# A two-layer graph network on one core: the edges beyond 256 of six half blocks share one tile

## Chip, core and metric

The kernel runs on one core of one Trainium2 chip. Times are device microseconds of one execution. Before the change the median of three runs is 955.73 us (955.54 to 957.74). The five engines are named as the profile names them: PE is TensorE (PEld its weight loads), DVE is VectorE, ACT is ScalarE, POOL is GpSimd, SP is SyncE.

## The reference

50000 nodes with 128 features, 25000 edges sorted by destination, all fp32. Layer 0 sums normalised source rows into destinations; layer 1 sums an edge message:

```python
h = relu(layernorm(x))
x = x + ((1 + eps) * h + segment_sum(h[src], dst)) @ W + b
h = relu(layernorm(x))
msg = relu(concat[h[dst], h[src], edge_attr, u[0]] @ W1.T + b1)
agg = segment_sum(msg, dst)
x = x + relu(concat[h, agg, u[0]] @ W2.T + b2)
```

(In the reference's names col is src, row is dst, and W1's blocks 0 and 1 take h[dst] and h[src], block 2 edge_attr.)

## The kernel before

The nodes lie in 49 blocks (NB) of 1024, each of two halves of 512. Each block is one **turn**. Since edges are sorted by destination, a half's edges are a window of consecutive ones, whose start is searched on chip in a **setup** (lines 153 to 275): DVE counts with compares (before, starts, reach), tests that every half keeps within fixed limits (few, good), and writes flag_i. All engines then read flag_i and take the fast path, or a general one that handles any graph.

A half has 256 **main** edges (two tiles of 128) and up to 64 **rest** edges; the rest of both halves fills a fifth tile. So a turn has five edge tiles (TILES): c = 0 to 3 main, c = 4 rest. load_pairs brings source, destination and its fp32 form (PW) by SP's queue, two DMAs a half.

**First stage** (layer 0, about 22 to 425 us, the loops of fast_pool, fast_vector, fast_scalar and fast_tensor up to their middle). POOL gathers five tiles of x rows by source (XG, L462, three slots) and computes rel, each edge's node number in the block. DVE takes mean and variance of two rows at a time (ST, L496: four calls on own rows, three on fetched ones, four on the new x1), makes HE = max(row - mean, 0) (L535), the scales RS, RX, NMR from ACT's SD (L520 to L525), and **one-hots** OH: iota == rel, times the scale (L545; 368, 336, 368, 336 columns for the main tiles, 2 x 112 for the rest, since rest edges can only have the last 112 nodes of a half, LATE). PE sums into PSUM: own rows transposed (L708), HE x OH for five tiles (L725, L729), then times w0 (L738). ACT normalises own rows (H, L630), evicts X1T (L669) and writes layer 1's input h1 (L642), which SP stores to h1_scratch, with x1 transposed in x1t_scratch. In 32 of these turns POOL also gathers one tile of h1 rows by destination (YS, L445, 16 slots of a turn's four tiles), as far as they are stored; 32 more follow at the end of its loop.

**Second stage** (layer 1). POOL gathers five tiles of h1 rows by source (YG, L452, three slots: those of t + 3 once src_made says turn t's are used) and YS, some 2.9 a turn, evenly. SP loads the block's h1 (YD), edge_attr columns (EA, 2 x 320), x1 (XR), and the destinations of the rest edges, spread to all partitions (DB). PE in turn i does, in this order: w2 times h1 transposed (from_h1, L769), the summing M2 x OH of the turn before (L784, L789), the rest messages (three products with 128 columns, L774), the main ones (512 columns, L774), the selections of the next turn, its YG transposes, M2 = messages x w2 (five tiles, L830), and the fifth YG transpose (L835). A **selection** brings h1[dst]: for main edges YS is transposed (L754); for rest edges PE multiplies the last 128 rows of the half (YD) with a one-hot OHT that DVE makes from DB (L581, L758). ACT evicts SELT, SRCT (in RT), the messages MSGT and M2, and at the end ZR (L679). DVE transposes h1 blockwise (L604, 16 instructions), makes the five one-hots (L592), OHT for two turns ahead, and adds ZR to XR (L610), which SP stores.

The order on every engine is the order in which this code is written; waits are semaphores by name.

Of the kernel before, what the change touches and what calls it, by code (L numbers as in the profile page):

```python
# [9 lines left out]
I32 = mybir.dt.int32  # L10
# [22 lines left out]
LEAST = [0, 128, 140, 180]  # L33
MOST = [128, 320, 256, 320]
# [4 lines left out]
HALF_WINDOW = 320  # L39
MAIN, REST = 256, 64  # L40
# [4 lines left out]
OH_COLS = OH_AT[4] + 2 * LATE  # L45
OHT_COLS = 2 * REST
# [3 lines left out]
assert MOST[0] <= P <= LEAST[1] and MOST[2] <= MAIN and MOST[3] <= HALF_WINDOW <= LEAST[2] + LEAST[3]  # L50
# [5 lines left out]
C_COLS = 1158  # L56
# [4 lines left out]
def gnn_kernel(nc, x, pairs, dst, dst_last, eaT, consts, limits, iota, src_col, dst_col, dstf_col, out):  # L61
# [7 lines left out]
    with ExitStack() as ctx:  # L69
# [14 lines left out]
        iota_n = sb("iota_n", [P, SUPER])  # L84
# [6 lines left out]
        PW = sb("pair_windows", [P, NB, TILES, 4], I32)  # L91
        rel = sb("rel", [P, NB, TILES])
# [18 lines left out]
        def load_pairs(eng, t, h):  # L111
            at = window_start(eng, 2 * t + h)
            eng.dma_start(PW[:, t, 2 * h:2 * h + 2, :], pairs[bass.ds(at, MAIN), :].rearrange("(c p) w -> p c w", p=P))\
               .then_inc(pair_in[t % PAIR_SLOTS], 16)
            eng.dma_start(PW[REST * h:REST * (h + 1), t, 4, :], pairs[bass.ds(at + MAIN, REST), :])\
               .then_inc(pair_in[t % PAIR_SLOTS], 16)

        with ExitStack() as setup:
# [20 lines left out]
            eps1 = ssb("eps1", [P, 4])  # L139

# [18 lines left out]
            eps_link = sem("eps_link")  # L159
            table_loaded = sem("table_loaded")  # L160
# [17 lines left out]
            def _(act):  # L178
# [3 lines left out]
                   .then_inc(dst_in, 16)  # L182
                act.wait_ge(memsets, 1)
# [15 lines left out]
            def _(pe):  # L199
# [7 lines left out]
                                 start=True, stop=True).then_inc(before_turned, 1)  # L207
                pe.wait_ge(good_ready, 1)
# [4 lines left out]
            def _(dve):  # L213
# [42 lines left out]
                dve.wait_ge(before_ready, 1)  # L256
                nc.vector.tensor_scalar(reach[:, 0:3], before[:, 1:4], before[:, 0:1], None, ALU.subtract)\
# [5 lines left out]
                dve.wait_ge(reach_ready, 2)  # L263
                nc.vector.tensor_tensor(enough[:, :], reach[:, :], L[:, L_LEAST:L_LEAST + 4], ALU.is_ge).then_inc(tested, 1)
# [12 lines left out]
        with ExitStack() as scope:  # L277
# [7 lines left out]
            OH = fsb("OH", [P, 2, OH_COLS])  # L285
            RT = fsb("RT", [P, SUPER])
# [22 lines left out]
            SRCT = RT[:, 0:WINDOW]  # L309
# [28 lines left out]
            db_in = ring("db_in", E_SLOTS)  # L338
            xr_in = ring("xr_in", 2)
            oht_ready = sem("oht_ready")  # L340
# [27 lines left out]
            def fast_sync(sp):  # L368
# [5 lines left out]
                def load_window(t):  # L374
# [3 lines left out]
                    for h in range(2):  # L378
                        at = window_start(sp, 2 * t + h)
                        sp.dma_start(DB[:, t % E_SLOTS, h, :],  # L380
                                     dst[bass.ds(at + MAIN, REST)].rearrange("(a e) -> a e", a=1).partition_broadcast(P))\
                          .then_inc(db_in[t % E_SLOTS], 16)
                        sp.dma_start(EA[:, t % E_SLOTS, h, :], eaT[:, bass.ds(at, HALF_WINDOW)])\
                          .then_inc(ea_in[t % E_SLOTS], 16)

                def load_h1(t):
                    if t >= Y_SLOTS:
                        sp.wait_ge(sel_made, t - Y_SLOTS + 1)
# [54 lines left out]
            def fast_pool(pool):  # L443
# [6 lines left out]
                def fetch_src(t):  # L450
                    for c in range(TILES):
# [4 lines left out]

                for t in range(NB):
                    pool.wait_ge(pair_in[t % PAIR_SLOTS], 64 * (t // PAIR_SLOTS + 1))
                    if t >= G_SLOTS:
                        pool.wait_ge(he_made, t - G_SLOTS + 1)  # L460
                    for c in range(TILES):
# [3 lines left out]
                            .then_inc(g_in[t % G_SLOTS], 16)  # L465
                    nc.gpsimd.tensor_scalar(rel[:, t, :], PW[:, t, :, 2].bitcast(F32), float(t * SUPER), None,
# [27 lines left out]
            def fast_vector(dve):  # L494
# [8 lines left out]
                def stats_fetched(t):  # L503
                    dve.wait_ge(g_in[t % G_SLOTS], 16 * TILES * (t // G_SLOTS + 1))
                    for k, c in enumerate((0, 2, 3)):
# [22 lines left out]
                def fetched_h(t):  # L528
# [4 lines left out]
                    for c in range(TILES):  # L533
                        s = 8 + c if c < 4 else 13
                        last = nc.vector.tensor_scalar(HE[:, q, c, :], XG[:, t % G_SLOTS, c, :], ST[:, q, s, 1:2], 0.0,  # L535
# [3 lines left out]
                def onehots(t):  # L539
# [3 lines left out]
                    for c in range(TILES):  # L543
                        s = 8 + c if c < 4 else 13
                        last = nc.vector.tensor_scalar(onehot_of(q, c), nodes_of(c), rel[:, t, c:c + 1],  # L545
                                                       RX[:, q, s:s + 1], ALU.is_equal, ALU.mult)
                    last.then_inc(onehot, 1)

                def onehot_of(q, c):
                    if c < 4:  # L550
                        return OH[:, q, OH_AT[c]:OH_AT[c + 1]]
                    return OH[:, q, OH_AT[4]:OH_COLS].rearrange("p (h n) -> p h n", h=2)

                def nodes_of(c):
                    if c < 4:
                        return iota_n[:, NODE_RANGE[c][0]:NODE_RANGE[c][1]]
# [607 lines left out]
```

## Time and profile before

| | us |
|---|---|
| runs, median of 3 | 955.73 |
| the profiled execution's own time | 954.71 |
| its span | 952.9 |
| setup, to flag_i | 17.3 |
| last first-stage instruction of DVE ends | 425.4 |
| POOL's last gather starts | 912.8 |

A row of the timeline gives start, duration, engine with line, operation with the tiles out<-in, shapes, a count where alike neighbours are merged, and in brackets the idle time ahead of it with what ended it. Instructions of an engine overlap at their ends, so what one costs its engine is the step from its start to the next one's. A PE matrix product in fp32 shows as two records, a transpose as one. A gather (DMA_INDIRECT) on POOL's row is the writing of its descriptors; the data land later.

### The profile page before, as it was taken

To read this page: it belongs to the slowest core of one execution; us is meant where nothing else is said; L and a number is where in the kernel's file an instruction comes from. 1 tells how busy PE (TensorE), PEld (TensorE's weight loads), DVE (VectorE), ACT (ScalarE), POOL (GpSimd) and SP (SyncE) were. 2 spreads that over 40 slices of the span, in tenths; PEclk is the share of its full clock that TensorE was granted. 3 is DMA by queue.
4 is the path that set the end of the run, shared out by engine and by line. 5 is a ranking of instruction groups with operands and counts; after the bars stand their busy time and mean duration, and the time that the engine had idled before them with its cause. 6 is when DMAs were issued, how large, how long until landed. Compare 5 with 4: busy or idle time off the path is not lost.

```text
span 952.9 us, 16852 instructions
## 1 busy us (share of the span) xinstructions
PE 874.9 (92%) x4469; PEld 604.7 (63%) x4469; DVE 877.6 (92%) x2437; ACT 586.6 (62%) x1328; POOL 685.4 (72%) x743
## 2 busy tenths in 40 slices
PE   0599999999999999975999999999999999999996
PEld 0366666666666666643666666667667667667664
DVE  3699999999999999947899999999999999999994
ACT  0489999999999999981344344344344344344342
POOL 2777777777777777777777777777777777777720
PEclk9999999999999999997999999999999999999999
DMA  3569999999999999766788888888888888888864
GB/s 103 122 196 247 251 251 250 252 254 251 273 259 277 259 251 258 249 205 197 176 250 243 236 252 244 239 251 245 240 249 236 245 239 251 245 240 250 245 177 150
DMA packets 259744, 221.81 MB, mean 233 GB/s; under 512 B 66220, under 2 KB 229488, under 8 KB 259648
## 3 DMA queue, kind: packets, MB, share of 16 engines
q1 hardware_dynamic: 236464, 175.10, 62.1%
q0 software_dynamic: 22144, 45.40, 19.3%
q8 instruction: 37, 0.61, 0.3%
q14 instruction: 59, 0.48, 0.2%
q10 hardware_dynamic: 1040, 0.22, 0.1%
HBM read 143.56 MB, written 77.07 MB: 232 GB/s over the span
## 4 chain that ended last, share of the span: by engine, by line
DVE 35%; PE 30%; ACT 21%; issue 6%; DMA 2%; POOL 2%; SPq 1%; POOLq 0%; ACTq 0%; DVEq 0%
DVE H1T L604 15%; PE pw L774 9%; ACT H L642 8%; ACT H L630 7%; DVE ST L496 7%; PE ps L784 7%; PE ps L769 5%; DVE OH L545 3%; ACT X1T L669 3%; DVE XR L610 3%; PE pw L830 3%; DVE OH L592 2%; DVE HE L535 2%; POOL XG L462 2%; ACT RT L652 1%
## 5 line engine op out<-in xcount | busy, mean ns | idle before, releaser
L604 DVE STREAM_TRANSPOSE H1T<-YD 32x256 f32<-32x256 f32 x784 | 341.5, 436 | 10.1
L462 POOL DMA_INDIRECT XG<-in_x_dram,pair_windows x245 | 237.5, 969 | 89.9 <-issue 79.7
L452 POOL DMA_INDIRECT YG<-h_scratch,pair_windows x245 | 238.0, 971 | 74.7 <-issue 73.2
L445 POOL DMA_INDIRECT YS<-h_scratch,pair_windows x196 | 192.9, 984 | 55.2 <-issue 54.8
L630 ACT ACTIVATE H<-XD,NMR,RX 128x128 f32<-128x128 f32 x392 | 163.6, 516 | 2.9 <-DVE NMR L525 2.9
L679 ACT ACTIVATE H<-ps,c_cols 128x1024 f32<-128x1024 f32 x49 | 54.6, 1115 | 160.3 <-PE ps L789 160.3
L642 ACT ACTIVATE H<-pw,NMR,RX 128x128 f32<-128x128 f32 x392 | 142.3, 469 | 2.2 <-DVE NMR L525 1.3
L725 PE MATMUL ps<-OH,HE 128*128 128x368 f32 (+1 forms) x392 | 125.6, 464 | 0.0
L784 PE MATMUL ps<-OH,HE 128*128 128x368 f32 (+1 forms) x392 | 124.1, 459 | 0.7 <-ACT HE L694 0.7
L738 PE MATMUL ps<-RT,w0s 128*128 128x512 f32 x196 | 97.6, 619 | 20.2 <-ACT RT L652 19.8
L784 PEld LDWEIGHTS ps<-OH,HE 128*128 128x128 f32 x392 | 74.4, 190 | 56.4 <-issue 23.0
L769 PE MATMUL ps<-H1T,consts_sb 128*128 128x512 f32 x196 | 94.1, 603 | 9.4 <-DVE H1T L604 9.4
L545 DVE TENSOR_SCALAR OH<-iota_n,rel,RX 128x368 f32<-128x368 f32 (+2 forms) x245 | 93.1, 445 | 0.0
L725 PEld LDWEIGHTS ps<-OH,HE 128*128 128x128 f32 x392 | 71.5, 193 | 33.2 <-issue 1.3
L685 ACT ACTIVATE HE<-pw,c_cols 128x512 f32<-128x512 f32 x49 | 33.8, 691 | 91.1 <-PE pw L774 91.1
L592 DVE TENSOR_SCALAR OH<-iota_n,rel 128x368 f32<-128x368 f32 (+2 forms) x245 | 80.0, 392 | 1.6
L708 PEld LDWEIGHTS ps<-consts_sb,H 128*128 128x128 f32 x392 | 46.4, 143 | 43.7 <-issue 25.1
L496 DVE BATCH_NORM_STATS2 ST<-XD 128x6 f32<-128x256 f32 x196 | 69.0, 411 | 4.7 <-issue 4.7
L496 DVE BATCH_NORM_STATS2 ST<-pw 128x6 f32<-128x256 f32 x196 | 69.2, 412 | 4.1 <-PE pw L717 4.1
L774 PE MATMUL pw<-EA,consts_sb 128*128 128x128 f32 (+1 forms) x196 | 70.8, 443 | 0.8 <-ACT RT L697 0.8
L774 PE MATMUL pw<-SELT,consts_sb 128*128 128x128 f32 (+1 forms) x196 | 69.3, 435 | 0.0
L774 PE MATMUL pw<-RT,consts_sb 128*128 128x128 f32 x196 | 68.8, 434 | 0.0
(87 smaller groups left out, 1379.9 us busy)
## 6 DMA issues: line engine op xcount, KB each, us to landing
XD<-in_x_dram SPq DMA_DIRECT2D x49, 512.0 KB, 5.6
x1t_scratch<-X1T SPq DMA_DIRECT2D x49, 512.0 KB
h_scratch<-H SPq DMA_DIRECT2D x49, 512.0 KB
YD<-h_scratch SPq DMA_DIRECT2D x49, 512.0 KB, 5.5
XR<-x1t_scratch SPq DMA_DIRECT2D x49, 512.0 KB, 5.1
out_dram<-XR SPq DMA_DIRECT2D x49, 512.0 KB, 2.8
EA<-in_eaT_dram SPq DMA_DIRECT2D x98, 160.0 KB, 3.9
XG<-in_x_dram,pair_windows POOLq DMA_INDIRECT x245
```

Source lines behind the costliest of these rows:

```text
L445: nc.gpsimd.indirect_dma_start(out=YS[:, t % D_SLOTS, c, :], out_offset=None, in_=h1_dram[0:min(t + 2, NB) * SUPER, :], in_offset=bass.Ind ...
L452: nc.gpsimd.indirect_dma_start(out=YG[:, t % E_SLOTS, c, :], out_offset=None, in_=h1_dram, in_offset=bass.IndirectOffsetOnAxis(ap=PW[:, t, ...
L462: nc.gpsimd.indirect_dma_start(out=XG[:, t % G_SLOTS, c, :], out_offset=None, in_=x, in_offset=bass.IndirectOffsetOnAxis(ap=PW[:, t, c, 0: ...
L496: return nc.vector.bn_stats(ST[:, t % 2, 2 * k:2 * k + 2, :].rearrange("p a b -> p (a b)"), rows)
L545: last = nc.vector.tensor_scalar(onehot_of(q, c), nodes_of(c), rel[:, t, c:c + 1], RX[:, q, s:s + 1], ALU.is_equal, ALU.mult)
L604: last = nc.vector.transpose(h1t[f:f + BLOCK, :, n:n + BLOCK], h1[n:n + BLOCK, :, f:f + BLOCK])
L630: last = nc.scalar.activation(H[:, q, j, :], XD[:, t % X_SLOTS, j, :], ACT.Relu, bias=NMR[:, q, j:j + 1], scale=RX[:, q, j:j + 1])
L642: last = nc.scalar.activation(H1[:, t % S_SLOTS, j, :], ps[2 + t % 2][:, j * D:(j + 1) * D], ACT.Relu, bias=NMR[:, q, 14 + j:15 + j], scal ...
L725: nc.tensor.matmul(to[:, lo:hi], HE[:, q, c, :], OH[:, q, OH_AT[c]:OH_AT[c + 1]], start=False, stop=False, skip_group_check=True)
L769: last = nc.tensor.matmul(z[:, at], w2[0], H1T[:, t % 2, at], start=True, stop=False, skip_group_check=True)
L774: return nc.tensor.matmul(to, w, v, start=(k == 0), stop=(k == 2), skip_group_check=True)
L784: nc.tensor.matmul(z[:, lo:hi], M2[:, c * P:(c + 1) * P], OH[:, t % 2, OH_AT[c]:OH_AT[c + 1]], start=False, stop=False, skip_group_check=True)
```

## The change

The rest edges of three turns, so of six halves, share one tile of 128 **slots** (SHARE, group g = turn // 3; 17 groups). Which edge stands in which slot is worked out in the setup: over is how many edges each half has beyond 256, a small product with a table of ones gives running sums, and a compare with the slot number picks the half (rest_i: the edge's number, or E and more for an empty slot). A test (fits) that no group has more than 128 joins flag_i. POOL gathers the slots' source and destination (PR), 16 bytes each.

The rest work is then done in turns t with t % 3 == 0 alone: one XG gather by PR in the first stage (four otherwise) and one HE; one one-hot OHR of 672 columns, for the last 112 nodes of six halves; in the second stage three gathers into YR (h1 by source, h1 by destination, and edge_attr rows from a new copy that is not transposed), three transposes, three rest products, one M2. The summing with the rest tile (two products of 112 columns) stays in every turn. DB, OHT, L758 and L835 go; EA has 256 columns a half; pairs take one DMA a half. SELT is 7 x 128 columns in a rest turn and 4 x 128 else, SRCT 4 x 128.

```diff
-                        sp.dma_start(DB[:, t % E_SLOTS, h, :],
...
-                        sp.dma_start(EA[:, t % E_SLOTS, h, :], eaT[:, bass.ds(at, HALF_WINDOW)])\
+                        sp.dma_start(EA[:, t % E_SLOTS, h, :], eaT[:, bass.ds(at, MAIN)])\
...
                 def fetch_src(t):
-                    for c in range(TILES):
+                    if t % SHARE == 0:
+                        fetch_rest(t // SHARE)
+                    for c in range(4):
...
+                def fetch_rest(g):
+                    if g >= 2:
+                        pool.wait_ge(sel_made, SHARE * (g - 2) + 1)
+                    for k, (table, at) in enumerate(((h1_dram, PR[:, g, 0:1]), (h1_dram, PR[:, g, 1:2]),
+                                                     (eas, rest_i[:, g:g + 1]))):
+                        nc.gpsimd.indirect_dma_start(
+                            out=YR[:, g % 2, k, :], out_offset=None, in_=table,
+                            in_offset=bass.IndirectOffsetOnAxis(ap=at, axis=0)).then_inc(yr_in[g % 2], 16)
...
+                fetch_pairs(0)
                 for t in range(NB):
...
+                    g = t // SHARE
+                    if t % SHARE == 0:
+                        pool.wait_ge(pr_in, 16 * (g + 1))
+                        nc.gpsimd.indirect_dma_start(
+                            out=XG[:, t % G_SLOTS, 4, :], out_offset=None, in_=x,
...
+                        if g + 1 < GROUPS:
+                            fetch_pairs(g + 1)
...
-                    for k, c in enumerate((0, 2, 3)):
+                    for k, c in enumerate((0, 2, 3) if rest else (0, 2)):
...
                 def onehot_2(t):
...
-                    for c in range(TILES):
+                    if t % SHARE == 0:
+                        g = t // SHARE
+                        nc.vector.tensor_scalar(rest_onehots(g), late_nodes, rel_r[:, g:g + 1], None, ALU.is_equal)
+                    for c in range(4):
...
-                    if i + 2 < NB:
-                        onehot_t(i + 2)
...
+                        many = 7 * P if t % SHARE == 0 else 4 * P
+                        nc.scalar.copy(SELT[:, 0:many], pw[:, bank4:bank4 + many]).then_inc(sel_kept, 1)
...
+                def select(t):
+                    pe.wait_ge(ys_in[t % D_SLOTS], 64 * (t // D_SLOTS + 1))
+                    for c in range(4):
...
+                    if t % SHARE == 0:
+                        pe.wait_ge(yr_in[g % 2], 48 * (g // 2 + 1))
+                        for k in range(3):
+                            last = nc.tensor.matmul(tail[:, k * P:(k + 1) * P], YR[:, g % 2, k, :], ident,
...
-                        message(0, srcs[:, 0:P], w1[2], ea[:, :, MAIN:])
-                        message(1, srcs[:, 0:P], w1[0], SELT[:, 512:640])
-                        message(2, srcs[:, 0:P], w1[1], SRCT[:, 0:P]).then_inc(rest_made, 1)
+                        if t % SHARE == 0:
+                            for k, w in enumerate((w1[1], w1[0], w1[2])):
+                                last = message(k, srcs[:, 0:P], w, SELT[:, (4 + k) * P:(5 + k) * P])
+                            last.then_inc(rest_made, 1)
...
-                        if t >= 2:
-                            pe.wait_ge(m2_kept, t - 1)
-                        for j in range(CHUNKS):
-                            last = select(t, j)
-                        last.then_inc(sel_made, 1)
+                        if t >= 1:
+                            pe.wait_ge(sel_kept, t)
+                        select(t)
...
                         pe.wait_ge(msg_kept, i + 1)
-                        for c in range(TILES):
+                        if i >= 1:
+                            pe.wait_ge(m2_kept, i)
+                        for c in range(4 + (i % SHARE == 0)):
...
-                        pe.wait_ge(sel_kept, t + 1)
-                        nc.tensor.matmul(tail[:, 384:512], YG[:, t % E_SLOTS, 4, :], ident, is_transpose=True, start=True,
-                                         stop=True, skip_group_check=True).then_inc(src_made, 1)
```

How the order moves. PE, second stage, from the selections of a turn to its sums, before (L754 and L758 selections, L824 and L835 YG, L830 M2, L769 from_h1):

```order
L754 MATMUL pw<-consts_sb,YS 128x128 [waits m2_kept,ys_in10,oht_ready,yd_in1]
L754 MATMUL pw<-consts_sb,YS 128x128
L758 MATMUL pw<-OHT,YD 128x64
L754 MATMUL pw<-consts_sb,YS 128x128 x2
L824 MATMUL pw<-consts_sb,YG 128x128 [waits rest_kept,yg_in1]
L824 MATMUL pw<-consts_sb,YG 128x128 x3
L830 MATMUL pw<-consts_sb,HE 128x128 [waits msg_kept]
L830 MATMUL pw<-consts_sb,HE 128x128 x3
L830 MATMUL ps<-consts_sb,HE 128x128
L835 MATMUL pw<-consts_sb,YG 128x128 [waits sel_kept]
L769 MATMUL ps<-H1T,consts_sb 128x512 [waits z2_kept,h1t_made]
```

and changed, with the selections of a rest turn (L824 YS and L830 YR, L891 YG, L900 M2, L840 from_h1; lines of the changed kernel):

```order
L824 MATMUL pw<-consts_sb,YS 128x128 [waits ys_in12,sel_kept]
L824 MATMUL pw<-consts_sb,YS 128x128 x3
L830 MATMUL pw<-consts_sb,YR 128x128 [waits yr_in0]
L830 MATMUL pw<-consts_sb,YR 128x128 x2
L891 MATMUL pw<-consts_sb,YG 128x128 [waits rest_kept,yg_in0]
L891 MATMUL pw<-consts_sb,YG 128x128 x3
L900 MATMUL pw<-consts_sb,HE 128x128 [waits m2_kept,msg_kept]
L900 MATMUL pw<-consts_sb,HE 128x128 x3
L840 MATMUL ps<-H1T,consts_sb 128x512 [waits z2_kept,h1t_made]
```

The waits for YD and OHT are gone from the selections, those for sel_kept and m2_kept stand one place earlier and later, and nothing follows the M2 products. POOL, second stage, two turns before (L452 YG, L445 YS):

```order
L452 DMA YG<-h_scratch,pair_windows 128x128 [waits src_made]
L452 DMA YG<-h_scratch,pair_windows 128x128 x4
L445 DMA YS<-h_scratch,pair_windows 128x128 x3
L452 DMA YG<-h_scratch,pair_windows 128x128 [waits src_made]
L452 DMA YG<-h_scratch,pair_windows 128x128 x4
L445 DMA YS<-h_scratch,pair_windows 128x128 [waits sel_made]
L445 DMA YS<-h_scratch,pair_windows 128x128 x2
```

and changed, a rest turn and the one after it (L513 YR, L498 YG, L489 YS):

```order
L513 DMA YR<-h_scratch,pair_rests 128x128 [waits sel_made,src_made]
L513 DMA YR<-h_scratch,pair_rests 128x128
L513 DMA YR<-in_eas_dram,rest_edges 128x128
L498 DMA YG<-h_scratch,pair_windows 128x128 x4
L489 DMA YS<-h_scratch,pair_windows 128x128 x3
L498 DMA YG<-h_scratch,pair_windows 128x128 [waits src_made]
L498 DMA YG<-h_scratch,pair_windows 128x128 x3
```

The three YR gathers stand ahead of their turn's YG.

## Rows read from the trace of the kernel before

**Rows 1.** The page: busy us (share of the span) and instructions of each engine.
```profile
PE 874.9 (92%) x4469; PEld 604.7 (63%) x4469; DVE 877.6 (92%) x2437; ACT 586.6 (62%) x1328; POOL 685.4 (72%) x743
```

**Rows 2.** Busy time by windows: window, its length, busy us of the engines, granted clock.
```profile
426.00:432.00 6.00, 3.40 (x11) 2.37 (x12) 0.00 (x0) 2.98 (x8) 4.71 (x5) 0.50 0.87 244
500.00:900.00 400.00, 400.00 (x2003) 271.78 (x2001) 389.39 (x937) 161.13 (x275) 304.56 (x313) 1.00 0.84 244
```

**Rows 3.** Timeline, first stage, DVE and ACT: start us, us, engine, line, operation.
```profile
312.02 1.28 ACT L669 ACTIVATE X1T<-ps,consts_sb 128x512 f32<-128x512 f32 x2
...
312.59 0.70 ACT L669 ACTIVATE X1T<-ps,consts_sb 128x512 f32<-128x512 f32 x1
...
313.08 0.18 DVE L525 SCALAR_TENSOR_TENSOR NMR<-ST,RX 128x22 f32<-128x22 f32 x1
313.18 1.89 DVE L545 TENSOR_SCALAR OH<-iota_n,rel,RX 128x368 f32<-128x368 f32 x5
313.30 2.91 ACT L642 ACTIVATE H<-pw,NMR,RX 128x128 f32<-128x128 f32 x8
...
318.24 1.08 DVE L496 BATCH_NORM_STATS2 ST<-XG 128x6 f32<-128x256 f32 x3
...
319.83 1.27 ACT L669 ACTIVATE X1T<-ps,consts_sb 128x512 f32<-128x512 f32 x2
```

**Rows 4.** Timeline, second stage, one turn of PE.
```profile
711.36 0.40 PE L774 MATMUL pw<-EA,consts_sb 128*128 128x128 f32 x2
...
712.04 1.02 PE L774 MATMUL pw<-EA,consts_sb 128*128 128x512 f32 x2
...
714.62 0.38 PE L754 MATMUL pw<-consts_sb,YS 128*128 128x128 f32 x2
...
715.40 0.60 PE L824 MATMUL pw<-consts_sb,YG 128*128 128x128 f32 x4
...
715.84 1.06 PE L830 MATMUL pw<-consts_sb,HE 128*128 128x128 f32 x8
...
716.73 0.39 PE L830 MATMUL ps<-consts_sb,HE 128*128 128x128 f32 x2
...
716.96 0.27 PE L835 MATMUL pw<-consts_sb,YG 128*128 128x128 f32 x1
...
717.07 1.88 PE L769 MATMUL ps<-H1T,consts_sb 128*128 128x512 f32 x4
...
721.58 0.40 PE L774 MATMUL pw<-EA,consts_sb 128*128 128x128 f32 x2
```

**Rows 5.** Timeline, second stage, one turn of DVE.
```profile
709.68 1.62 DVE L592 TENSOR_SCALAR OH<-iota_n,rel 128x368 f32<-128x368 f32 x5
...
711.23 0.41 DVE L581 TENSOR_SCALAR OHT<-DB,consts_sb 128x64 f32<-128x64 f32 x2
...
711.55 1.21 DVE L610 TENSOR_TENSOR XR<-H,XR 128x1024 f32<-128x1024 f32 x1
...
712.69 7.18 DVE L604 STREAM_TRANSPOSE H1T<-YD 32x256 f32<-32x256 f32 x16
```

**Rows 6.** Timeline, POOL: its first and last gather of the second stage and one between.
```profile
432.24 0.94 POOL L452 DMA_INDIRECT YG<-h_scratch,pair_windows  x1 [0.31 <-issue]
...
709.93 0.98 POOL L445 DMA_INDIRECT YS<-h_scratch,pair_windows  x1 [0.30 <-issue]
...
912.78 0.94 POOL L445 DMA_INDIRECT YS<-h_scratch,pair_windows  x1 [0.30 <-issue]
```

**Rows 7.** Timeline, PE: the first YS transpose of the last turn.
```profile
929.38 0.38 PE L754 MATMUL pw<-consts_sb,YS 128*128 128x128 f32 x2
```

**Rows 8.** Timeline, the end of the setup on DVE.
```profile
17.18 0.15 DVE L275 TENSOR_SCALAR flag_i<-pw 1x1 int32<-1x1 f32 x1 [0.20 <-PE pw L209]
```

**Rows 9.** DMA issues: tensors, queue, operation, count, median us from issue to landing.
```profile
YS<-h_scratch,pair_windows POOLq DMA_INDIRECT x196, 4.5
```

**Rows 10.** Timeline, PE at the join of the two stages.
```profile
442.74 3.73 PE L769 MATMUL ps<-H1T,consts_sb 128*128 128x512 f32 x4 [9.44 <-DVE H1T L604]
```

More of the change, by code:

```diff
@@ L139, in gnn_kernel @@
             eps1 = ssb("eps1", [P, 4])
+            W = GROUPS * STEPS
+            S = ssb("steps_sb", [HALVES, 3, W])
+            over = ssb("over", [HALVES, P])
+            from_edge = ssb("from_edge", [HALVES, P])
+            fits = ssb("fits", [HALVES, GROUPS])
+            all_fit = ssb("all_fit", [HALVES, 1])
+            step = ssb("step", [P, GROUPS, STEPS])
+            edge = ssb("edge", [P, GROUPS])
             dst_in = sem("dst_in")
@@ L207, in _ @@
                                  start=True, stop=True).then_inc(before_turned, 1)
+                pe.wait_ge(spread_ready, 2)
+                pe.wait_ge(steps_in, 16)
+                nc.tensor.matmul(ps[0][:, 512:512 + W], over[:, :], S[:, 0, :], start=True, stop=True).then_inc(steps_made, 1)
+                nc.tensor.matmul(ps[1][:, 512:512 + W], over[:, :], S[:, 1, :], start=True, stop=False)
+                nc.tensor.matmul(ps[1][:, 512:512 + W], from_edge[:, :], S[:, 2, :], start=False, stop=True)\
+                  .then_inc(steps_made, 1)
                 pe.wait_ge(good_ready, 1)
@@ L263, in _ @@
                 dve.wait_ge(reach_ready, 2)
+                nc.vector.tensor_scalar(over[:, :], reach[:, 3:4].broadcast_to([HALVES, P]), -float(MAIN), 0.0, ALU.add,
+                                        ALU.max).then_inc(spread_ready, 1)
                 nc.vector.tensor_tensor(enough[:, :], reach[:, :], L[:, L_LEAST:L_LEAST + 4], ALU.is_ge).then_inc(tested, 1)
@@ L532, in fetched_h @@
                         dve.wait_ge(r_made, t - 1)
-                    for c in range(TILES):
+                    for c in range(4 + (t % SHARE == 0)):
                         s = 8 + c if c < 4 else 13
-                        last = nc.vector.tensor_scalar(HE[:, q, c, :], XG[:, t % G_SLOTS, c, :], ST[:, q, s, 1:2], 0.0,
+                        last = nc.vector.tensor_scalar(HE[:, q if c < 4 else t // SHARE % 2, c, :], XG[:, t % G_SLOTS, c, :], ST[:, q, s, 1:2], 0.0,
                                                        ALU.subtract, ALU.max)
@@ L1138 @@
     consts[:, C_PIDX] = _np.arange(P)
+    steps = _np.zeros((HALVES, 3, GROUPS, STEPS), f4)
+    step_const = _np.zeros((GROUPS, STEPS), f4)
+    for g in range(GROUPS):
+        halves = range(SHARE_HALVES * g, min(SHARE_HALVES * (g + 1), HALVES))
+        for j in range(STEPS):
+            steps[halves[0]:halves[0] + min(j, len(halves)), 0, g, j] = 1.0
+            if j < len(halves):
+                steps[halves[0]:halves[j], 1, g, j] -= 1.0
+                steps[halves[j], 2, g, j] += 1.0
+                step_const[g, j] += MAIN
+            else:
+                step_const[g, j] += E
+        for k in (1, 2):
+            steps[:, k, g, 1:] -= steps[:, k, g, :-1].copy()
+        step_const[g, 1:] -= step_const[g, :-1].copy()
+    consts[:, C_STEP:C_COLS] = step_const.reshape(-1)[None, :]
+    ea_rows = _np.zeros((E_PAD, D), f4)
+    ea_rows[0:E] = a["edge_attr_128"]
+    late = _np.arange(SHARE_HALVES)[:, None] * HALF + MARKS[3] + _np.arange(LATE)[None, :]
     limits = _np.zeros((SEARCH_ROWS, L_COLS), f4)
@@ L1152 @@
     laid = dict(x=x, pairs=pairs, dst=dst_f, dst_last=_np.ascontiguousarray(dst_f[SEARCH_ROW - 1::SEARCH_ROW][0:SEARCH_ROWS]),
-                eaT=ea_t, consts=consts, limits=limits, iota=_np.arange(SUPER).astype(f4), src_col=column(src_col),
+                eaT=ea_t, consts=consts, limits=limits, eas=ea_rows,
+                steps=steps.reshape(HALVES, -1), iota=_np.concatenate([_np.arange(SUPER), late.reshape(-1)]).astype(f4), src_col=column(src_col),
                 dst_col=column(dst_col), dstf_col=column(dst_f[0:E_TILES * P]))
```

187 lines of the change are left out of this document (104 added, 83 removed).

## The prediction

> **What bounds the kernel now.** I read the busy shares of the page first: PE and DVE 92% each, POOL 72%, ACT 62% [rows 1]. Shares over a kernel of two stages settle little, so next the stages. Over 400 us of the second stage the busy time by windows has PE busy all the time, DVE 97% and POOL 76% [rows 2]. Then one turn of each stage in the timeline, where start-to-start steps show what an instruction costs its engine.
>
> First stage, a turn of 7.81 us (L669 at 312.02, again at 319.83 [rows 3]). DVE runs its list without a gap. ACT almost: its two X1T evictions start 0.57 us apart, but H1 (L642) starts 0.71 us after the second, at 313.30, just as DVE's NMR ends (313.08 + 0.18). So DVE sets the turn, and ACT's own work is 7.81 - 0.14 = 7.67 us.
>
> Second stage, a turn of 10.22 us (L774 at 711.36, again at 721.58 [rows 4]). PE goes from one instruction to the next without a pause; DVE does too (1.55 + 0.32 + 1.14 + 7.18 = 10.19 us [rows 5]). POOL is the third to look at: it starts a gather every 1.28 us from 432.24 to 912.78, 377 in a row (245 YG, 132 YS: 376 steps, 480.54 us [rows 6]). Its "idle" is the 0.30 us of issue ahead of each gather, not a wait. POOL never stops, it has merely finished 16.6 us before PE uses its last tile, at 929.38 [rows 7]. That lead is what counts below.
>
> **The change, part by part.**
>
> *PE, second stage.* Two turns in three lose the rest messages (712.04 - 711.36 = 0.68), the fifth M2 product (716.96 - 716.73 = 0.23) and the late YG transpose L835 (0.11), and their selection falls from 0.78 to the 0.44 that four transposes take (L824, 715.40 to 715.84) [rows 4]: 10.22 - 0.68 - 0.23 - 0.11 - 0.34 = 8.86 us. Every third turn keeps the rest work and has seven transposes, 7 x 0.11 = 0.77, for 0.78: 10.10 us. Mean 9.27 us. The waits on sel_kept and m2_kept only change place: M2(i) now waits for the copy of the turn before, long done. Behind them stand only PE's own next products, and ACT waits for those.
>
> *DVE, second stage.* The two OHT operations go (0.32) and the fifth one-hot (1.55 / 5 = 0.31): 10.22 - 0.63 = 9.59 us. Every third turn has a 672-column one-hot instead. No row has one. From 64 columns at 0.16 (L581) to 326 on average at 0.31 (L592) the slope is 0.57 ns a column, so I take 0.51; the bounds are 0.31 and, as three full ones, 0.93 [rows 5]. Mean 9.59 + 0.51/3 = 9.76 us.
>
> *POOL, second stage.* The fifth YG gather goes, 49 of them, and 17 groups get three (both ends' h1, edge_attr): 245 - 49 + 51 = 247. With 132 YS that is 379 gathers after the first stage, two more than now. I price the new ones as 128-row gathers like any other, 1.278 us; a step is at best 1.25 (0.95 + 0.30). POOL alone needs (4 + 1 + 2.87) x 1.278 = 10.1 us a turn, more than PE's 9.27 and DVE's 9.76. So **POOL becomes the bound**, once its lead is eaten up.
>
> Here the Trainium skill would see it otherwise. By its page Perfetto Trace Analysis, section Identifying the Most-Contended Engine, occupancy names the bottleneck among Vector, Scalar and GpSimd; by that rule POOL at 76% has room and DVE at 97% is the next bound, and the sum would be that of the first rival below, about 929 us. The row of steps without pauses decides against it.
>
> What slows a gather are DVE's operations: 0.98 us beside a one-hot (709.93) and 0.94 beside transposes (912.78) [rows 6]. The wide one-hot replaces narrower ones, so I add nothing for it. The Trainium skill, SBUF — State Buffer, Who interferes with whom, has tensor_scalar in a two-port mode block descriptor writing for the whole instruction; priced so, 17 wide ones of 0.51 us would add 8.7 us. The row shows 0.04, not a whole instruction.
>
> *ACT and SyncE, second stage.* ACT's rest copies go in two turns of three, and its SELT copy has 896 columns for 640 in the third; at 40% busy [rows 2] that hides. SyncE loses two DB transfers a turn and 64 of 320 EA columns; its next YD goes out earlier. The new wait of a rest fetch, for a selection six turns back, is met long before. All at nothing; without the cover of ACT's idle time the wider SELT would cost half of X1T's 0.57 us step [rows 3] in 17 turns, 5 us.
>
> *First stage.* DVE loses a fetched one-hot (at most 1.89 / 5 = 0.38), a statistics operation (1.08 / 3 = 0.36) and an HE each non-rest turn [rows 3]. In the wide turn (0.51 for 0.38) it keeps the other two savings, since fetched rows are handled one turn later; so every DVE turn falls below 7.67 and ACT sets it, at 0.14 us less. ACT's list is untouched, so nothing more is won. Only turns before POOL's last first-stage gather count, since 32 YS of 1.25 us then follow in series: with the ramp some 38, 38 x 0.14 = 5.3 us. POOL itself has 4 + 1/3 + 1/3 gathers a turn there for 5.
>
> *Setup.* Eight short DVE operations, each waiting for the one before or for PE, now stand ahead of flag_i. A step there costs 0.15 to 0.25 us (flag_i: 0.20 waited, 0.15 run [rows 8]): +2.0. The first pair gather stands in front of the first XG, +1.25, of which the 3-slot ring gives back most: +2.5 together, bounds +1 and +4. The longer iota row and the new table load beside searches that already wait elsewhere: nothing; without that cover 1 us.
>
> *The wide selection at the join.* Select(0) now waits for three more gathers, 3 x 1.25 = 3.75 us after 432.24, plus 4.5 us to land [rows 9]: 440.5. PE now waits 9.44 us for H1T, until 442.74 [rows 10], which DVE delayed by waiting for DB; that wait goes and this one takes its place. No gain, no loss on PE; POOL does not wait for it.
>
> **The sum.** POOL's first YG or YR gather starts at 432.24 - 5.3 + 2.5 = 429.4. 378 steps of 1.278 = 483.1 later the last YS starts: 912.5. It lands 4.5 us later [rows 9], 917.0. From that transpose to the end is the same work as from 929.38 to 952.9 now: 23.5 us. Span 940.5. So the gain is the lead of 16.6 less 4.5 of landing plus 0.3: 12.4 us. The profiled execution took 954.71 us for a span of 952.9, so 942.3; its time is 1.0 below the median of the runs, 955.73, against which the change is measured: **943 us**. About 0.3% (2.9 us) is what a measurement of this kernel tells from no change.
>
> **Rivals.**
>
> *POOL's lead holds and DVE is the bound* (0.10). If gathers come at 1.25 or below and the first-stage saving is larger, the second stage runs at 9.76: 46 x (10.22 - 9.76) = 21, first stage 2.8, and some 3 of the 9.44 us of the H1T wait at the join: 929 us. Against it: 378 x 0.028 = 10.6 us is the most that a step of 1.25 brings, which is 932.
>
> *POOL's step grows* (0.07). At 1.32 us, 378 x 0.042 = 16 us more: 958, no change or worse. For it: PE and DVE ask for more per microsecond. Against it: SyncE's transfers shrink (no DB, EA 256 columns for 320), and DVE's blocking operations are fewer.
>
> *The clock falls* (0.05), slower. A rest turn asks POOL for 7 + 3 gathers, 12.8 us, the others for about 7, 8.9 us; once the lead is gone PE stands still for up to 4 us every third turn. After such a stop, at the join, the granted clock was 0.50 from 426 to 432 [rows 2]; that is 1.2 GHz. At half clock PE's turn is 18.5, so with a share h of the time there it is 9.27 / (1 - h/2): from h = 0.19 on, PE is slower than today's 10.22. At 0.30 it is 10.9, 49 x 0.7 = 34 us on top of the forecast: 977 us. Against it: shorter waits in every first-stage turn leave the clock at 1.00, and where POOL sets the pace PE has 0.8 us a turn to spare.
>
> *The fast path is not taken* (under 0.01): a group of six halves with over 128 edges beyond 256. 25000 edges on 98 halves are 255 each, spread about 16, so six exceed by some 40 in all. The general path would take many times as long.
>
> **How the numbers follow.** POOL as the bound, 0.77. Its own bounds: step 1.25 or 1.30 (-10.6, +8.3), setup and first stage +-3, half clock in the tail after a last stop, up to +3: 931 to 952. The range 930 to 952 takes in the lower rival's edge and leaves the two slow ones out. Faster by over 0.3% (below 952.8): 0.77 + 0.10, of which 0.01 goes, and a part of the growing step: 0.87. Within 0.3%: 0.06. Slower: 0.07.
>
> **What would show it.** Right: POOL gathers at 1.28 us to the end, the last YS near 912, and PE idle ahead of L824/L830 or L891 with a DMA of YS, YR or YG as the releaser, mostly in rest turns and only in the later part; PE turns near 9.8 early, 10.1 late; first-stage turns of 7.67 with no ACT wait for NMR; flag_i near 19 us. Wrong: DVE without a gap to the end (first rival), gathers of 1.32, or a granted clock of 0.5 away from the join. The forecast falls with the step of a gather, or if POOL's first gather moves by more than 3 us.

## The result and the profile after

The changed kernel takes 954.58 us (median, 950.77 to 957.97) against 956.81 us (954.91 to 959.58) for the kernel before, run beside it: a ratio of 0.9972, 95% interval 0.9963 to 0.9982. It is faster by 0.3%, at the edge of what this measurement can tell from no change. The forecast of 943.0 us and its range, 930 to 952 us, missed it. The profiled execution has a span of 953.0 us where 940.5 was worked out.

The page of the changed kernel: busy time of each engine, then the chain of waits that ended last, by engine and by line.

```profile
PE 842.2 (88%) x4025; PEld 563.3 (59%) x4025; DVE 845.8 (89%) x2221; ACT 559.1 (59%) x1264; POOL 693.7 (73%) x747
...
ACT 33%; POOL 33%; issue 14%; PE 12%; DMA 4%; DVE 0%; POOLq 0%; ACTq 0%
```

PE lost 33 us of work and DVE 32 us against [rows 1], yet the span is the same: the work that was taken out left idle time behind. The chain has no DVE in it, but POOL with its share of "issue". Busy time by windows (window, its length, busy us of PE, PEld, DVE, ACT and POOL, granted clock, DMA share, GB/s) says the same: PE stood still for 26 of 400 us where [rows 2] had it busy all the time, and the clock stayed at its upper level, 2.4 GHz; the lower one shows at the join, as before.

```profile
426.00:432.00 6.00, 0.00 (x0) 0.00 (x0) 4.15 (x12) 0.00 (x0) 4.78 (x5) 0.50 0.96 241
500.00:900.00 400.00, 373.57 (x1633) 235.47 (x1632) 379.04 (x841) 143.02 (x223) 307.36 (x305) 1.00 0.75 232
```

What PE waited for between 440 and 925 us (total, times, longest): gathers, YG above all.

```profile
PE pw L891 <- DMA YG<-h_scratch,pair_windows: 23.3, 20, 2.5
PE pw L830 <- DMA YR<-in_eas_dram,rest_edges: 3.0, 3, 1.1
PE pw L824 <- DMA YS<-h_scratch,pair_windows: 2.0, 1, 2.0
```

And POOL never stops, as in [rows 6]. Its first and last gather of the second stage in the timeline, and the first transpose of the last turn on PE, which answers to [rows 7]:

```profile
425.95 1.06 POOL L513 DMA_INDIRECT YR<-h_scratch,pair_rests  x1 [0.30 <-issue]
...
923.80 0.94 POOL L489 DMA_INDIRECT YS<-h_scratch,pair_windows  x1 [0.30 <-issue]
```
```profile
926.80 0.72 PE L824 MATMUL pw<-consts_sb,YS 128*128 128x128 f32 x4 [3.35 <-DMA YS<-h_scratch,pair_windows]
```

There were 379 gathers as forecast, but 378 steps took 497.85 us: **1.317 us a step** where the prediction had carried over 1.278. POOL is the bound, and its step has grown. The groups of POOL between 425 and 925 us (count, busy us, mean ns, idle time before) show where: the idle time ahead of a gather is still 0.30 us each, and the gather itself takes longer, 1008 ns for a YG where the kernel before had 971 (245 of them, 433 to 915 us).

```profile
L498 POOL DMA_INDIRECT YG<-h_scratch,pair_windows x196 | 197.5, 1008 | 59.7 <-issue 58.5 <-PE pw L891 1.2
L489 POOL DMA_INDIRECT YS<-h_scratch,pair_windows x133 | 131.2, 986 | 40.5 <-issue 39.6 <-PE pw L824 0.6 <-PE pw L830 0.3
L513 POOL DMA_INDIRECT YR<-h_scratch,pair_rests x34 | 36.8, 1082 | 10.6 <-issue 9.4 <-PE pw L891 1.2
L513 POOL DMA_INDIRECT YR<-in_eas_dram,rest_edges x17 | 18.8, 1107 | 5.2 <-issue 5.2
```

Means hide how it comes about. Three stretches of POOL's timeline, and DVE's closing add (L681, L610 before) in the same stretches:

```profile
617.03 1.46 POOL L498 DMA_INDIRECT YG<-h_scratch,pair_windows  x1 [0.30 <-issue]
...
627.57 1.14 POOL L498 DMA_INDIRECT YG<-h_scratch,pair_windows  x1 [0.30 <-issue]
...
636.70 1.80 POOL L513 DMA_INDIRECT YR<-in_eas_dram,rest_edges  x1 [0.30 <-issue]
```
```profile
616.46 1.21 DVE L681 TENSOR_TENSOR XR<-H,XR 128x1024 f32<-128x1024 f32 x1
...
626.67 1.21 DVE L681 TENSOR_TENSOR XR<-H,XR 128x1024 f32<-128x1024 f32 x1
...
636.47 1.21 DVE L681 TENSOR_TENSOR XR<-H,XR 128x1024 f32<-128x1024 f32 x1
```

These gathers start 0.57, 0.90 and 0.23 us after an add, take 1.46, 1.14 and 1.80 us, and all end 0.82 us after it does (618.49 against 617.67, 628.71 against 627.88, 638.50 against 637.68). Beside transposes a gather takes 0.94. Of the 49 adds of the changed kernel 32 hold a gather so, at a mean of 1.62 us, 0.68 too long: 21.6 us in sum, of the 25.2 that the 379 gathers take above 0.945 us each. (The expectations below say 22.9: that counts every gather that overlaps an add.) The kernel before had it too. There 43 adds held a gather, but for 0.20 us each, 8.7 us in sum: POOL and DVE both turned in 10.22 us, and in most turns one gather started 0.34 us ahead of the add, which costs nothing, and the next 0.91 us into it. This row of the kernel before, beside the add at 711.55 of [rows 5], is the one that should have been read:

```profile
712.47 1.11 POOL L445 DMA_INDIRECT YS<-h_scratch,pair_windows  x1 [0.30 <-issue]
```

So the theory: **the closing add, whose two inputs both lie in SBUF, holds a gather that starts during it until it ends**, and the change moved the gathers to a worse place in it. The rivals: the wide one-hot holds the gathers (B); the three new gathers of a group are dearer in themselves (C); any DVE operation of that length holds one, wherever its inputs lie (D).

### The profile page after: what moved, and what is told of

It is laid out like the page before. It is cut to its first block, busy times and chain, and to the rows that moved or that the text cites. A ratio compares the mean times of both kernels' runs of the same rounds, so it can differ in the third digit from the quotient of the medians.

```text
span 953.0 us, 15071 instructions
## 1 busy us (share of the span) xinstructions
PE 842.2 (88%) x4025; PEld 563.3 (59%) x4025; DVE 845.8 (89%) x2221; ACT 559.1 (59%) x1264; POOL 693.7 (73%) x747
## 4 chain that ended last, share of the span: by engine, by line
ACT 33%; POOL 33%; issue 14%; PE 12%; DMA 4%; DVE 0%; POOLq 0%; ACTq 0%
POOL YG L498 16%; ACT H L711 15%; ACT H L699 11%; POOL YS L489 10%; POOL YR L513 5%; ACT RT L721 3%; PE pw L845 3%; PE ps L855 3%; ACT SD L730 2%; DMA YG<-h_scratch,pair_windows 2%; ACT X1T L738 2%; PE ps L840 2%; POOL XG L523 2%; PE pw L900 1%; DMA YR<-in_eas_dram,rest_edges 1%
## 5 line engine op out<-in xcount | busy, mean ns | idle before, releaser
L675 DVE STREAM_TRANSPOSE H1T<-YD 32x256 f32<-32x256 f32 x784 | 341.7, 436 | 37.0 <-PE ps L840 24.6
L523 POOL DMA_INDIRECT XG<-in_x_dram,pair_windows x196 | 192.4, 982 | 71.6 <-issue 53.0
L498 POOL DMA_INDIRECT YG<-h_scratch,pair_windows x196 | 197.5, 1008 | 59.7 <-issue 58.5
L489 POOL DMA_INDIRECT YS<-h_scratch,pair_windows x196 | 193.9, 989 | 55.3 <-issue 53.7
L699 ACT ACTIVATE H<-XD,NMR,RX 128x128 f32<-128x128 f32 x392 | 175.6, 640 | 2.5 <-DVE NMR L598 2.5
L711 ACT ACTIVATE H<-pw,NMR,RX 128x128 f32<-128x128 f32 x392 | 147.7, 595 | 0.9 <-DVE NMR L598 0.9
L840 PE MATMUL ps<-H1T,consts_sb 128*128 128x512 f32 x196 | 94.3, 604 | 0.0
L621 DVE TENSOR_SCALAR OH<-iota_n,rel,RX 128x368 f32<-128x368 f32 x196 | 79.9, 468 | 0.0
L681 DVE TENSOR_TENSOR XR<-H,XR 128x1024 f32<-128x1024 f32 x49 | 59.3, 1211 | 16.8 <-ACT H L748 16.8
L663 DVE TENSOR_SCALAR OH<-iota_n,rel 128x368 f32<-128x368 f32 x196 | 68.4, 410 | 2.7 <-PE ps L859 1.7
L738 ACT ACTIVATE X1T<-ps,consts_sb 128x512 f32<-128x512 f32 x98 | 68.5, 814 | 1.2 <-PE ps L811 1.1
L781 PE MATMUL ps<-consts_sb,H 128*128 128x128 f32 x392 | 52.0, 276 | 17.6 <-ACT H L699 17.6
```

The source lines that it names most:

```text
L489: nc.gpsimd.indirect_dma_start(out=YS[:, t % D_SLOTS, c, :], out_offset=None, in_=h1_dram[0:min(t + 2, NB) * SUPER, :], in_offset=bass.Ind ...
L498: nc.gpsimd.indirect_dma_start(out=YG[:, t % E_SLOTS, c, :], out_offset=None, in_=h1_dram, in_offset=bass.IndirectOffsetOnAxis(ap=PW[:, t, ...
L523: nc.gpsimd.indirect_dma_start(out=XG[:, t % G_SLOTS, c, :], out_offset=None, in_=x, in_offset=bass.IndirectOffsetOnAxis(ap=PW[:, t, c, 0: ...
L675: last = nc.vector.transpose(h1t[f:f + BLOCK, :, n:n + BLOCK], h1[n:n + BLOCK, :, f:f + BLOCK])
L699: last = nc.scalar.activation(H[:, q, j, :], XD[:, t % X_SLOTS, j, :], ACT.Relu, bias=NMR[:, q, j:j + 1], scale=RX[:, q, j:j + 1])
L711: last = nc.scalar.activation(H1[:, t % S_SLOTS, j, :], ps[2 + t % 2][:, j * D:(j + 1) * D], ACT.Relu, bias=NMR[:, q, 14 + j:15 + j], scal ...
```

## The experiments

**The add with one input in PSUM (e1).**

```diff
-nc.vector.tensor_tensor(XR[:, t % 2, :], ZR[:, t % 2, :], XR[:, t % 2, :], ALU.add)
+nc.vector.tensor_tensor(XR[:, t % 2, :].rearrange("p (h n) -> p h n", h=2),
+                        ps[0][:, HALF:].unsqueeze(1).broadcast_to([P, 2, HALF]),
+                        XR[:, t % 2, :].rearrange("p (h n) -> p h n", h=2), ALU.add)
```

> The closing add of the second stage (DVE, 1024 columns, 1.21 us) reads XR from SBUF and, in place of relu(z), 512 columns of PSUM twice over that the first stage left behind; the relu term is so missing from the output. All else is the changed kernel. Theory (a gather that meets this add is held until it ends, because both of the add's inputs lie in SBUF): the add's 22.9 us of holding vanish, POOL's mean step in the second stage falls from 1.317 to 1.25-1.26 us, its last gather starts near 901 instead of 923.8, and the time falls to 930-935 us, where PE's mean turn of 9.27 takes over. Rival B (the wide one-hot holds the gathers) and rival C (the three new gathers of a group are dearer in themselves): the step stays at 1.31 and the time at 953-956. Rival D (any DVE operation of that length holds a gather, wherever its inputs lie): the step stays at 1.31, too.

Measured: 932.39 us, ratio 0.9746 (0.9725 to 0.9766). The step is 1.258 us (426.25 to 901.68), and 923.80 - 901.68 = 22.1 us have gone from POOL's row. The groups of POOL, 430 to 930 us, have all four kinds at 0.95 us, the new ones too, so C falls with B and D:

```profile
L498 POOL DMA_INDIRECT YG<-h_scratch,pair_windows x196 | 186.6, 952 | 59.7 <-issue 59.1 <-PE pw L893 0.6
L489 POOL DMA_INDIRECT YS<-h_scratch,pair_windows x132 | 125.8, 953 | 40.2 <-issue 39.9 <-PE pw L832 0.3
L513 POOL DMA_INDIRECT YR<-h_scratch,pair_rests x32 | 30.5, 953 | 9.9 <-issue 9.4 <-PE pw L893 0.5
L513 POOL DMA_INDIRECT YR<-in_eas_dram,rest_edges x16 | 15.2, 950 | 4.9 <-issue 4.9
```

The add is no shorter, and a gather that starts 0.23 us into it takes 0.95 us, not 1.80. From this run's timeline, POOL and DVE:

```profile
744.66 0.95 POOL L513 DMA_INDIRECT YR<-h_scratch,pair_rests  x1 [0.30 <-issue]
...
744.43 1.20 DVE L681 TENSOR_TENSOR XR<-ps,XR 128x1024 f32<-128x1024 f32 x1
```

Gathers meet the adds at the same places as in the changed kernel (0.22, 0.57 and 0.90 us into them), and none of them is held. What sets the end now is DVE, with 46% of the chain of waits that ended last, and POOL has 6%: DVE is busy for 195.1 of the 200 us from 500 to 700, with adds 9.84 us apart on average.

**Without the wide one-hot (e2).**

```diff
-if t % SHARE == 0:
-    g = t // SHARE
-    nc.vector.tensor_scalar(rest_onehots(g), late_nodes, rel_r[:, g:g + 1], None, ALU.is_equal)
```

> The wide one-hot of the second stage (672 columns, one per three turns) is left out; the sums use the first stage's, which carry the scale, so the shared edges are weighted wrongly. Theory: only 12 gathers overlapped it, with 1.8 us in sum, so the step goes from 1.317 to about 1.312 and the time stays at 950-955 us. Rival B (the wide one-hot is what lengthened the step by 0.039): the step falls to about 1.28 and the time to 938-942 us.

Measured: 956.36 us, ratio 1.0000 (0.9984 to 1.0017); the step is 1.310 us. B is out: without the wide one-hot the step is 0.007 us shorter, where B had 0.037. The time is 1.4 us above the 950 to 955 expected.

**One gather fewer in each group (e3).**

```diff
-for k, (table, at) in enumerate(((h1_dram, PR[:, g, 0:1]), (h1_dram, PR[:, g, 1:2]),
-                                 (eas, rest_i[:, g:g + 1]))):
+for k, (table, at) in enumerate(((h1_dram, PR[:, g, 0:1]), (h1_dram, PR[:, g, 1:2]))):
...
-pe.wait_ge(yr_in[g % 2], 48 * (g // 2 + 1))
+pe.wait_ge(yr_in[g % 2], 32 * (g // 2 + 1))
...
+nc.vector.memset(YR[:, :, 2, :], 0.0)
```

> One of the three gathers that a group of three turns makes in the second stage is left out (the edge features of the shared tile, 17 gathers in all; zeros stand in their place). If POOL's row of gathers is what ends the kernel, 17 x 1.317 = 22 us go: the last gather starts near 901 and the time is 930-935 us, the floor being PE's mean turn. If PE or DVE were the bound of the changed kernel, the time stays at 953-956 us. Rival C (this gather is much dearer than the others): the fall would be over 22 us on POOL's row, with the mean step of the rest under 1.29; by the theory the step of the rest stays within 1.29-1.33.

Measured: 935.60 us, ratio 0.9772 (0.9752 to 0.9792). POOL's row does end the kernel: 17 gathers fewer, and the last one starts 16.8 us earlier, at 906.96. Of the 5.6 us missing to 17 steps of 1.317, the largest part was lost to the same hold: the step of the 362 that remain rose to 1.330, and 30 adds now held a gather, 24.6 us in sum for 21.6. The step is at the upper end of what had been allowed, and the last gather and the time come out later than expected (near 901; 930 to 935 us). It shows how the place of the gathers against the add moves with an edit elsewhere.

**The same edit of the add in the kernel before (e4)**, with the diff of e1.

> The same edit of the closing add in the kernel before (the relu term missing from its output). Theory: there 44 gathers met the add and were held 8.7 us in sum, so POOL's mean step falls from 1.278 to 1.25-1.26 and its last gather starts 7-10 us earlier, near 904; the time stays within 0.5% of 956, since PE and DVE set it there, not POOL. Rivals B, C and D: the step stays at 1.278.

Measured: 959.05 us, ratio 1.0026 (1.0017 to 1.0036). A YG takes 948 ns there, not 971, and the last gather starts at 910.73, only 2.0 us earlier, since POOL now waits 14.1 us for PE to free its slots:

```profile
L452 POOL DMA_INDIRECT YG<-h_scratch,pair_windows x245 | 232.2, 948 | 82.1 <-issue 68.0 <-PE pw L837 14.1
L445 POOL DMA_INDIRECT YS<-h_scratch,pair_windows x132 | 125.0, 947 | 40.3 <-issue 40.3
```

The step of 1.272 that comes of these waits is above the 1.25 to 1.26 expected; the gathers alone have shortened by what was expected. Without the hold the kernel before gained nothing: POOL was ahead there, and it is DVE, with 55% of the chain of waits that ended last, that sets the end.

**The whole computation with relu(z) kept in PSUM (e5).** The call of the add moves into turn_h1, behind the eighth transpose.

```diff
-if t >= 2:
-    act.wait_ge(out_ready, t - 1)
-nc.scalar.activation(ZR[:, t % 2, :], ps[1][:, :], ACT.Relu, bias=c2_col).then_inc(z2_kept, 1)
+if t >= 1:
+    act.wait_ge(out_ready, t)
+nc.scalar.activation(ps[0][:, :], ps[1][:, :], ACT.Relu, bias=c2_col).then_inc(z2_kept, 1)
...
-nc.vector.tensor_tensor(XR[:, t % 2, :], ZR[:, t % 2, :], XR[:, t % 2, :], ALU.add)
+nc.vector.tensor_tensor(XR[:, t % 2, :], ps[0][:, :], XR[:, t % 2, :], ALU.add)
...
+if f == BLOCK and t >= 2:
+    finish(t - 2)
...
-if 0 <= i - 2:
+if NB <= i:
     finish(i - 2)
...
-last = nc.scalar.copy(M2[:, 512:640], ps[0][:, 0:P])
+last = nc.scalar.copy(M2[:, 512:640], pw[:, 896:1024])
...
-spare, z = ps[0], ps[1]
+spare, z = pw[:, 896:1024], ps[1]
```

> The whole computation. ScalarE leaves relu(z) in the PSUM pair ps0 instead of SBUF's ZR, so the closing add has only XR in SBUF; the product of the shared edges moves from ps0 to a free quarter of the bank beside the shared tile's selections. As there is one such pair and not two ZR, the add stands after the eighth transpose of DVE's turn instead of at its end. Theory: as in the run with the stale PSUM operand no gather is held, POOL's mean step is 1.25-1.265 us and its last gather starts near 902; the end is then set by DVE's or PE's turn of 9.8-9.9 us: 929-936 us, 2.3-2.8% under the kernel before. Rival (the one PSUM pair makes ScalarE wait for the add, and PE for ScalarE): the step is 1.26, too, but turns grow to 10.1 or more and the time is 942-955.

Measured: 935.61 us, ratio 0.9787 (0.9768 to 0.9805). The step is 1.264 us, the last gather starts at 903.58, and none of the 46 gathers that start in or just before an add is held. In busy time by windows (columns as above) PE and DVE are both busy for 97% of the time:

```profile
500.00:700.00 200.00, 195.41 (x859) 123.73 (x858) 194.56 (x432) 74.53 (x117) 151.72 (x159) 1.00 0.78 238
```

This version computes all that the reference does and beats both kernels.

**The add cut in four (e6).**

```diff
+if c >= 2:
+    finish(t - 2, c - 2)
...
+at = slice(k * 256, (k + 1) * 256)
-nc.vector.tensor_tensor(XR[:, t % 2, :], ZR[:, t % 2, :], XR[:, t % 2, :], ALU.add)
+nc.vector.tensor_tensor(XR[:, t % 2, at], ZR[:, t % 2, at], XR[:, t % 2, at], ALU.add)
```

> The whole computation, with the add of 1024 columns (both inputs in SBUF) cut in four of 256 columns, three of them between the one-hots and one among the next transposes. Theory, with gathers held until the operation ends: a piece of 0.33 us can hold a gather for 0.33 at most, and by chance of meeting it the holding is about length squared over twice the step: 4 x 0.33 x 0.33 / 2.5 = 0.17 us a turn against 0.47 measured for the whole add (22.9 us over 49), so some 8 us in place of 23: step 1.275-1.285, last gather near 908, 936-942 us. Rival (what holds is the number of adds that a gather meets, or the sum of their time, however it is cut): the step stays at 1.31 or grows, 953-965 us.

Measured: 953.08 us, ratio 0.9969 (0.9956 to 0.9982). The step is as the theory has it, 1.275 us, with the last gather at 908.40 and 7.9 us of holding left, for some 8 expected. The time is not: it was worked out as if POOL still set the end. DVE does. Its timeline, the four pieces of a turn and what follows each:

```profile
705.94 0.42 DVE L689 TENSOR_TENSOR XR<-H,XR 128x256 f32<-128x256 f32 x1
706.28 0.48 DVE L665 TENSOR_SCALAR OH<-iota_n,rel 128x368 f32<-128x368 f32 x1
706.68 0.41 DVE L689 TENSOR_TENSOR XR<-H,XR 128x256 f32<-128x256 f32 x1
707.01 0.38 DVE L665 TENSOR_SCALAR OH<-iota_n,rel 128x336 f32<-128x336 f32 x1
707.31 0.41 DVE L689 TENSOR_TENSOR XR<-H,XR 128x256 f32<-128x256 f32 x1
707.65 1.77 DVE L677 STREAM_TRANSPOSE H1T<-YD 32x256 f32<-32x256 f32 x4
709.43 0.48 DVE L689 TENSOR_TENSOR XR<-H,XR 128x256 f32<-128x256 f32 x1
709.95 5.39 DVE L677 STREAM_TRANSPOSE H1T<-YD 32x256 f32<-32x256 f32 x12
```

From start to start three pieces cost 0.34, 0.33 and 0.34 us, the one among the transposes 0.52: 1.53, where the whole add cost 1.13 (636.47 to the next transpose at 637.60 in the changed kernel). DVE's turn grows to 10.06 us, 10.46 with the wide one-hot, mean 10.19: as long as POOL's was (497.85 / 49 = 10.16). The chain of waits that ended last now has 44% DVE and 6% POOL.

**The whole add at another place in DVE's turn (e7).** Of e5's diff the move alone:

```diff
+if f == BLOCK and t >= 2:
+    finish(t - 2)
...
-if 0 <= i - 2:
+if NB <= i:
     finish(i - 2)
```

> The whole computation, the add whole and with both inputs in SBUF, but after the eighth transpose of DVE's turn instead of at its end. Theory (what a gather loses depends on where in it the add starts, so on how the turns of POOL and DVE stand to each other): gathers are still held, those beside the add last up to 2 us, and the mean step lies anywhere from 1.27 to 1.34: 936-962 us. Rival (the place at the end of the turn, beside the one-hots and the wide one-hot, is what holds them): the step falls to 1.25-1.26 and the time to 930-935.

Measured: 961.46 us, ratio 1.0075 (1.0046 to 1.0105). The step is 1.323 us. 42 adds held a gather, 27.0 us in sum, all of them ending 0.81 to 0.82 us after the add. So the add's place beside the one-hots is not what holds a gather. e5 and e7 have their add at the same place in DVE's turn, with one input in PSUM and with both in SBUF: a step of 1.264 against 1.323, no gather held against 42, 935.61 us against 961.46.

**More destination rows gathered in the first stage (e8).**

```diff
-Y_SLOTS, E_SLOTS, D_SLOTS = 3, 3, 16
+Y_SLOTS, E_SLOTS, D_SLOTS = 3, 3, 20
...
-k = (t - DST_FROM) * INSIDE // (NB - DST_FROM)
-if t >= DST_FROM and k < (t + 1 - DST_FROM) * INSIDE // (NB - DST_FROM):
+at, to = [max(u - DST_FROM, 0) * INSIDE // (NB - DST_FROM) for u in (t, t + 1)]
+for k in range(at, to):
```

> The whole computation with 20 instead of 16 slots for destination rows, so that 48 instead of 32 of their gathers run inside the first stage and 16 fewer in the second; the add is untouched. If POOL's row ends the kernel, 16 x 1.317 = 21 us go from it, less what POOL starts later: the first gather of sources starts within 2 us of 426 if POOL's idle time in the first stage (0.8 us a turn) takes the added 16, the last near 903, 930-938 us; the step stays at 1.29-1.34, since the add is as it was. Rival (POOL is not the bound, or its first stage has no room): first gather at 440-447 and 950-957 us.

Measured: 939.33 us, ratio 0.9813 (0.9787 to 0.9838). The step stays, at 1.323, and the kernel gets faster through its count alone: 363 gathers. The first starts at 430.09, 4.1 us later than in the changed kernel, twice what was allowed for, so the first stage had room for most of the 16 but not all; the last starts at 908.94, not near 903, and the time is 1.3 us above the 930 to 938 expected.

## Why the prediction was wrong

**What held.** POOL became the bound, with PE waiting for YG, YR and YS, and no pause in POOL's row. The counts held (379 gathers), and so did most durations. DVE's adds stand 9.64 and 10.11 us apart (507.86, 517.50, 527.61) for 9.59 and 10.10 worked out; the wide one-hot takes 0.57 us alone and 0.48 to the next operation, for an estimate of 0.51. The clock rival did not come about: 1.00 over 400 us although PE stood still between turns.

**The step that failed** is the price of a gather: "What slows a gather are DVE's operations: 0.98 us beside a one-hot [...] and 0.94 beside transposes", with nothing added, and so 378 steps of 1.278. The two kinds of neighbours named were the harmless ones. The third operation of DVE's turn, the add of [rows 5], was left out of the list, and the mean of 1.278 contained its hold at the kindest phase. That rests on POOL and DVE turning at the same rate; the change took DVE to 9.64 and 10.11 us and gave POOL three more gathers in every third turn, so the phase could not stay. The lengthened step is worth 378 x 0.039 = 14.8 us: the held gathers are 12.9 of them (21.6 for 8.7), and about 1.9 lie beside the wide one-hots, for which the prediction added nothing. By the sum it is more than the miss of 12.5 us: the first gather started 3.5 us earlier than forecast (425.95 for 429.4), the steps cost 14.8 more, landing and last turn 29.2 us for 28.0; 940.5 - 3.5 + 14.8 + 1.2 = 953.0.

The rival *POOL's step grows* named 1.32 us and 958 and was given 0.07. Its size was right and its reason, that PE and DVE ask for more data per microsecond, was not: e1 moves the same data in less time with a step of 1.258. That DVE's "blocking operations are fewer" was no argument against it, as the add is the one that blocks and its count did not change.

The Trainium skill bore on this. SBUF — State Buffer, in Who interferes with whom, has two rules: some tensor_scalar modes take the port pair that VectorE shares with GpSimd, and a VectorE instruction with two inputs in SBUF contends with a GpSimd instruction that reads SBUF; whoever comes first keeps it for the whole instruction. The prediction weighed the first, at 8.7 us for the wide one-hots; in the changed kernel the 18 gathers beside one took 1.05 us on average and 1.16 at most, 1.9 us too long in sum, so none was held for the whole 0.57 us of the operation. It passed over the second. The second agrees with the runs (held with both inputs in SBUF, not held with one in PSUM, at the same 1.21 us) if a gather counts as an instruction that reads SBUF, which no run here tried by itself.

**Smaller terms.** The setup was dearer on its own row than worked out, flag_i at 20.19 us for 17.18 in [rows 8], yet POOL's first XG started only 0.82 us later (23.45 for 22.63), the pair gather ahead of it included; +2.5 was too much. From that first XG to the first gather of the second stage the changed kernel needs 7.1 us less than the kernel before (402.50 for 409.61), where 5.3 had been worked out. The first stage runs at 7.68 us a turn (L738 at 314.20 and 321.88, ACT without a wait), 7.67 forecast:

```profile
314.20 1.42 ACT L738 ACTIVATE X1T<-ps,consts_sb 128x512 f32<-128x512 f32 x2
...
321.88 1.42 ACT L738 ACTIVATE X1T<-ps,consts_sb 128x512 f32<-128x512 f32 x2
```
```profile
20.19 0.14 DVE L323 TENSOR_SCALAR flag_i<-pw 1x1 int32<-1x1 f32 x1
```

PE's turns came out at 9.39 us on average where it was not held up (28.18 us for three, L845 at 471.50 and 499.68), 0.12 above the 9.27 worked out and below the "near 9.8 early" that was to show the prediction right. The rival *POOL's lead holds and DVE is the bound*, 929 us, is near what e1 shows once gathers are not held: 932.39. With e1's edit in both kernels, which leaves the relu term out of both, the change is worth 26.7 us (932.39 against 959.05); as the kernels stand it is worth 2.2.

**What stays open.** Why the add in PSUM made the kernel before 0.3% slower: DVE's adds stand 10.29 us apart there (the median) for 10.21, and from 500 to 900 us the one-hots of 368 columns last 427 ns for 408, but no run shows what lengthens them. That the hold comes from the gather's own read of its indices in SBUF was not tried; it fits that most gathers which start ahead of the add pass it, and that those which start 0.05 us or more into it don't.

## What to carry to other kernels

The mean duration of an instruction that another engine can hold is a property of how the two turns stand to each other; before carrying it over to a kernel with other turns, sort its durations by what ran beside them, and price the worst neighbour at every phase (here 0.95 to 2.15 us about a mean of 0.97). An engine that issues without a pause has no slack to hide that, however low its busy share is. Where GpSimd gathers are the bound, keep one input of long VectorE operations in PSUM (e5); where they are not, as in the kernel before, the same edit gained nothing (e4).

## What was not expected of the hardware

A gather that starts 0.05 to 1.05 us into a VectorE tensor_tensor of 1.21 us with both inputs in SBUF ends 0.81 to 0.825 us after that operation does: so did all 43 such gathers before, 30 after, 34 in e2, 30 in e3, 42 in e7 and 29 in e8. At the edges it is less regular. Those that start later, up to its end, take 0.94 to 0.96 us, as they end after that moment anyway. One that starts 0.09 us ahead of it takes 0.98 us, but two that started 0.12 ahead took 2.15, and one that started 0.02 us into it, in e7, took 0.94. With one input in PSUM the same operation takes as long (1.21 us, 1.22 in e5) and held none of 31 gathers that started in this stretch of it in e1, 39 in e4 and 39 in e5. Cut in four of 256 columns it cost VectorE 1.53 us for 1.13, from start to start.
